# Up weights between the parts of a core's own tokens, and tokens transposed, copied and multiplied in parts of two tiles

## The chip, the cores and the metric

The program runs on the 8 cores of one Trainium2 chip, the same instructions on each, with no traffic between cores. A core has five engines with a queue of instructions each: TensorE (PE, with its weight loads shown as PEld), VectorE (DVE), ScalarE (ACT), GpSimd (POOL) and SyncE (SP, which here only issues DMAs). They are tied by semaphores. The metric is the device time of the slowest core, in microseconds.

## The reference

The input x is 8 sequences of 1,024 tokens of 256 numbers. After a layer norm, an attention-like part and a mixture of experts are added to x.

```python
xn = layernorm(x)
# attention: a decaying sum per head, RMS norm, output product
S = lam * S + k * v_t;  o_t = q . S            # lam = sigmoid(log_decay), one per head
o = o * rsqrt(mean(o*o) + 1e-6) * norm_weight;  attn = o @ o_w.T
# ffn: shared expert, and top-2 of 8 routed experts by groups
shared = (silu(xf @ sw1.T) * (xf @ sw3.T)) @ sw2.T
scores = softmax(xf @ w_gate.T);  # 2 of 4 groups, then 2 of 8 experts, with a bias
out = shared.at[flat_idx].add(routed_out)      # flat_idx: numbers of experts, so rows 0 to 7 alone
return x + attn + out
```

The routed results are added at the rows whose numbers are the chosen experts' numbers, so only the first 8 tokens get them. But the sums behind them go over all 8,192 tokens.

## The kernel before

Each core computes one sequence's output ("own" tokens, 8 tiles of 128 tokens) and one of the 8 routed rows. For that row it needs the router over all tokens.

Own tokens come in four parts of two tiles (`own`, 256 KB each). DVE computes each part's mean and variance (`layer_norm`), POOL the reciprocal root and the shift (`token_scale`), and ACT (parts 0 and 1) or DVE (parts 2 and 3) the normalised tiles `xn`. PE transposes them into PSUM (`transposes`), ACT copies them to SBUF as `xnt` (`copy_x`), in two halves of 512 tokens. From `xnt` PE makes the shared expert's up products (`up_part(i, m, n)`: half i, rows m, gate or up n, two products of 128x512 each with the weights `wup`), and DVE the decaying sum (`scan` into `e_sb`), whose squares (`e_squares` into `e_sq`) go through PE (`route_mean_squares`) into the same PSUM bank as the router's statistics.

The other cores' tokens come transposed, in seven pieces of 1 MB (`xt`). For each piece j PE makes router logits and sums (`route_x`), ACT squares it (`squares`), and PE sums the squares (`route_squares`). After piece 3 and after piece 7 ACT copies the bank (`copy_logits`), PE transposes it (`route_transposes`, batch 0 and 1), and DVE works through the routing of the batch, some 15 us of small instructions each. Behind that come the output products (`o_part`, `d_part`), the drains of their banks on ACT (`drain_o`, `drain_d`), the weight matrices of the routed row, its gathers and its sums.

The order on each engine is written out by hand. No scheduler changes it. SP's and ACT's queues issue the DMAs, in the order of the code. PE starts with products of ones with ones (`keep_clock`), whose result is not used. In the profile names, `pair` is PSUM.

Of the kernel before, what the change touches and what calls it, by code (L numbers as in the profile page):

```python
# [4 lines left out]
P = 128  # L5
CORES = 8
DIM = 256
KC = DIM // P
# [16 lines left out]
CLOCK_PRODUCTS = 14  # L25
# [19 lines left out]
OWN_TILES = NT * TT  # L45


def build(nc, x_t, x_own, x_row, small, w_up, w_down, w_o, w1, w2, w3, identity, consts, out_own, out_row):
# [13 lines left out]
    with ctx:  # L62
# [130 lines left out]
        tp = [[bank[0], bank[1]], [bank[2], bank[3]]]  # L193
# [4 lines left out]
        p_qk, p_wg, p_row = bank[6][:, 0:KC], bank[5][:, 0:EO], bank[2][:, 0:KC * E]  # L198
# [25 lines left out]
        esq_ready = sem("esq_ready")  # L224
# [57 lines left out]
        def _(pool):  # L282
# [22 lines left out]
            for i in range(OWN_PARTS):  # L305
                token_scale(i)
            G.memset(ws[:, :, 3 * E:SLOT], 0.0).then_inc(zeros_set, 1)
# [3 lines left out]
            G.tensor_tensor(row_shift[:, :], row_neg[:, :], row_rstd[:, :], ALU.mult).then_inc(row_step, 1)  # L311
            pool.wait_ge(ms_read, 1)
# [18 lines left out]
        def _(act):  # L331
# [3 lines left out]
            act.dma_start(cst[:, :], consts).then_inc(cst_in, 16)  # L335
# [35 lines left out]
            for i in range(OWN_PARTS // 2):  # L371
                act.wait_ge(ln_ready, i + 1)
                for t in range(OT * i, OT * i + OT):
                    A.activation(xn[:, t, :], own[:, t, :], ACT.Identity, bias=shift[:, t:t + 1],  # L374
                                 scale=rstd[:, t:t + 1]).then_inc(xn_ready[i], 1)
            copy_x(0)
            copy_x(1)
            squares(1)
            act.wait_ge(row_step, 6)
            A.activation(row_n[:, :], row[:, :], ACT.Identity, bias=row_shift[:, :], scale=row_rstd[:, :])\  # L380
                .then_inc(row_norm, 1)
            silu(0, 0)
            squares(2)
# [19 lines left out]
            act.wait_ge(power_set, 1)  # L403
            A.activation(silu_first[:, :], power[:, :], ACT.Silu)  # L404
# [15 lines left out]
            drain_o(0)  # L420
            act.wait_ge(row_h_tr, 1)
# [37 lines left out]
        def _(dve):  # L459
# [21 lines left out]
            def scan(i):  # L481
# [3 lines left out]
                for k in range(KC):  # L485
                    dve.wait_ge(xnt_ready, 2 * i + k + 1)
# [220 lines left out]
            V.memset(ones_b[:, :], 1.0).then_inc(ones_set, 1)  # L707
            dve.wait_ge(small_in, 16)
            done(V.tensor_tensor(qk[:, :], par[:, S_Q:S_Q + KC], par[:, S_K:S_K + KC], ALU.mult))
            layer_norm(0)  # L710
# [3 lines left out]
            layer_norm(1)  # L714
            layer_norm(2)
            layer_norm(3)

            def normalize(i):
                dve.wait_ge(ln_ready, i + 1)
                for t in range(OT * i, OT * i + OT):  # L720
                    V.tensor_scalar(xn[:, t, :], own[:, t, :], rstd[:, t:t + 1], shift[:, t:t + 1], ALU.mult, ALU.add)\
                        .then_inc(xn_ready[i], 1)

            normalize(2)
            dve.wait_ge(zeros_set, 4)
            dve.wait_ge(gate_mean, 1)
            done(V.tensor_copy(top[:, 0:EO], p_wg))
            for k in range(KC):
                done(V.tensor_tensor(wgx_blocks[:, k, :, 0:EO], wg[:, k, :].unsqueeze(1).to_broadcast([P, SLOTS, EO]),
                                     top[:, 0:EO].unsqueeze(1).to_broadcast([P, SLOTS, EO]), ALU.subtract))  # L730
            normalize(3)
# [6 lines left out]
            V.tensor_scalar(row_neg[:, :], row_mv[:, 0:1], -1.0, None, ALU.mult).then_inc(row_step, 1)  # L738
            dve.wait_ge(qk_sum, 1)
            done(V.tensor_copy(c_col[:, :], p_qk))  # L740
            done(V.tensor_copy(own_one_b[:, :], own_one))
            V.tensor_tensor(c_sq[:, :], c_col[:, :], c_col[:, :], ALU.mult).then_inc(params, 1)
            V.tensor_tensor(o_scale[:, :], c_col[:, :], par[:, S_NW:S_NW + KC], ALU.mult).then_inc(params, 1)
            scan(0)
# [91 lines left out]
        def _(pe):  # L836
            def transposes(i):
                at = OT * (i % 2)
                pe.wait_ge(xn_ready[i], OT)
                for k in range(KC):  # L840
                    for t in range(OT):
                        last = T.transpose(tp[i // 2][k][:, (at + t) * P:(at + t + 1) * P],  # L842
                                           xn[:, OT * i + t, k * P:(k + 1) * P], ident)
                    if at:
                        last.then_inc(tp_ready, 1)

            def up_part(i, m, n, parts=range(KC)):

                cols = slice(n * DIM + m * P, n * DIM + (m + 1) * P)
                for k in parts:  # L850
                    last = T.matmul(up[i][2 * m + n], wup[:, k, cols], xnt[:, i, k, :], start=(k == 0),  # L851
                                    stop=(k == KC - 1))
                if k == KC - 1:
# [22 lines left out]
            def route_mean_squares():  # L876
                pe.wait_ge(esq_ready, KC)
                for k in range(KC):
# [325 lines left out]
```

## Time and profile before

| | before |
|---|---|
| median of 3 runs (lowest to highest) | 80.39 us (80.08 to 80.72) |
| profiled execution, device time | 80.46 us |
| its span on the slowest core (core 7) | 78.7 us |
| spans of the 8 cores | 77.7 to 78.7 us |
| busy in the span: PE, DVE, ACT, POOL | 73.1, 58.0, 46.4, 9.5 us |
| granted TensorE clock, all cores | 1.000 |

The span goes from a core's first to its last instruction. The device time of the same execution is 1.8 us longer. Times in the rows are microseconds from the span's start, on core 7 unless another core is named.

### The profile page before, as it was taken

To read this page: it belongs to the slowest core of one execution; us is meant where nothing else is said; L and a number is where in the kernel's file an instruction comes from. 1 tells how busy PE (TensorE), PEld (TensorE's weight loads), DVE (VectorE), ACT (ScalarE), POOL (GpSimd) and SP (SyncE) were. 2 spreads that over 40 slices of the span, in tenths; PEclk is the share of its full clock that TensorE was granted. 3 is DMA by queue.
4 is the path that set the end of the run, shared out by engine and by line. 5 is a ranking of instruction groups with operands and counts; after the bars stand their busy time and mean duration, and the time that the engine had idled before them with its cause. 6 is when DMAs were issued, how large, how long until landed. Compare 5 with 4: busy or idle time off the path is not lost.

```text
span 78.7 us, 1924 instructions; the slowest of 8 cores (77.7 to 78.7 us)
## 1 busy us (share of the span) xinstructions
PE 73.1 (93%) x758; PEld 48.2 (61%) x758; DVE 58.0 (74%) x197; ACT 46.4 (59%) x67; POOL 9.5 (12%) x30
## 2 busy tenths in 40 slices
PE   3999989999997999999999997999989999999970
PEld 3999774564454544343553685728868777667760
DVE  2078787079999088999999899999989958993110
ACT  0245550799990699996077499243592655569300
POOL 6005753100000000700000110000420000000000
PEclk9999999999999999999999999999999999999999
DMA  0899999999999999679989700000000051032200
GB/s 5 228 196 256 311 298 327 321 362 362 331 317 333 317 360 325 253 222 294 296 242 335 221 21 4 0 0 0 0 0 12 0 212 54 0 133 70 71 9 1
DMA packets 4681, 13.96 MB, mean 177 GB/s; under 512 B 568, under 2 KB 832, under 8 KB 4544
## 3 DMA queue, kind: packets, MB, share of 16 engines
q1 hardware_dynamic: 4216, 13.63, 54.5%
q10 hardware_dynamic: 456, 0.21, 1.1%
q8 instruction: 6, 0.10, 0.5%
q14 instruction: 3, 0.02, 0.1%
HBM read 12.79 MB, written 1.05 MB: 176 GB/s over the span
## 4 chain that ended last, share of the span: by engine, by line
PE 41%; DVE 32%; DMA 11%; ACT 4%; issue 4%; SPq 2%; POOL 1%; POOLq 0%; DVEq 0%
PE pair L908 12%; DMA wup<-w_up 11%; PE pair L851 6%; DVE e_sb L488 6%; PE pair L1089 6%; PE pair L1074 4%; DVE xt L523 3%; PE pair L1058 2%; PE pair L1016 2%; PE pair L1039 2%; SPq L258 2%; DVE newton_t L578 2%; ACT L404 2%; DVE tok_rstd L580 2%; PE pair L931 2%
## 5 line engine op out<-in xcount | busy, mean ns | idle before, releaser
L851 PE MATMUL pair<-xnt,wup 128*128 128x512 f32 x32 | 16.0, 612 | 0.4 <-DMA wup<-w_up 0.4
L931 PE MATMUL pair<-ones 128*128 128x128 f32 x54 | 9.9, 352 | 1.3 <-DVE ones_b L707 1.3
L456 ACT ACTIVATE xt<-pair 128x1024 f32<-128x1024 f32 (+1 forms) x9 | 8.1, 929 | 3.8 <-PE pair L1074 3.8
L931 PEld LDWEIGHTS pair<-ones 128*128 128x128 f32 x54 | 9.1, 260 | 1.5 <-DVE ones_b L707 1.3
L851 PEld LDWEIGHTS pair<-xnt,wup 128*128 128x128 f32 x32 | 5.3, 189 | 5.5 <-issue 4.9
L908 PE MATMUL pair<-wo,e_sb 128*128 128x256 f32 x32 | 8.0, 389 | 0.4 <-ACT xt L411 0.4
L908 PE MATMUL pair<-wdn,xn 128*128 128x256 f32 x32 | 8.1, 392 | 0.0
L351 ACT ACTIVATE sq_b<-xt 128x2048 f32<-128x2048 f32 x4 | 7.4, 1901 | 0.0
L863 PE MATMUL pair<-xt,wgx 128*32 128x256 f32 x112 | 7.4, 382 | 0.0
L908 PEld LDWEIGHTS pair<-wo,e_sb 128*128 128x128 f32 x32 | 5.7, 190 | 1.7 <-ACT xt L411 0.8
L908 PEld LDWEIGHTS pair<-wdn,xn 128*128 128x128 f32 x32 | 5.7, 189 | 1.7 <-issue 0.8
L351 ACT ACTIVATE sq<-xt 128x2048 f32<-128x2048 f32 x3 | 5.6, 1906 | 0.0
L863 PEld LDWEIGHTS pair<-xt,wgx 128*32 128x32 f32 x112 | 3.3, 109 | 3.4 <-issue 1.5
L1089 PE MATMUL pair<-xt,ws 128*32 128x128 f32 x128 | 4.9, 278 | 0.0
L362 ACT ACTIVATE l_sb<-pair 128x512 f32<-128x512 f32 x2 | 1.2, 598 | 5.9 <-PE pair L863 5.9
L863 PE MATMUL pair<-sq_b,wsq 128*32 128x256 f32 x64 | 4.2, 380 | 0.0
L343 ACT ACTIVATE xnt<-pair 128x512 f32<-128x512 f32 x4 | 2.2, 596 | 3.3 <-PE pair L842 3.3
L411 ACT ACTIVATE xt<-pair,rms 128x256 f32<-128x256 f32 x6 | 2.5, 473 | 2.2 <-PE pair L908 2.2
L313 POOL TENSOR_TENSOR rms<-rms,power 128x8 f32<-128x8 f32 x1 | 1.6, 1635 | 17.7 <-DVE rms L528 17.7
L374 ACT ACTIVATE xn<-own,shift,rstd 128x256 f32<-128x256 f32 x4 | 2.2, 595 | 2.7 <-POOL shift L303 2.7
L1074 PE MATMUL pair<-a_blk,ws_tr_sb 64*128 64x256 f32 x32 | 3.8, 322 | 0.0
L1089 PEld LDWEIGHTS pair<-xt,ws 128*32 128x32 f32 x128 | 3.1, 109 | 1.1 <-issue 0.3
(179 smaller groups left out, 128.2 us busy)
## 6 DMA issues: line engine op xcount, KB each, us to landing
xt<-x_t SPq DMA_DIRECT2D x7, 1024.0 KB, 17.5
xt<-w SPq DMA_DIRECT2D x4, 512.0 KB, 6.3
own<-x_own SPq DMA_DIRECT2D x4, 256.0 KB, 5.2
sq<-w SPq DMA_DIRECT2D x1, 1024.0 KB, 11.6
out_own<-own SPq DMA_DIRECT2D x4, 256.0 KB
wup<-w_up SPq DMA_DIRECT2D x1, 512.0 KB, 8.9
wdn<-w_down SPq DMA_DIRECT2D x1, 256.0 KB, 20.6
wo<-w_o SPq DMA_DIRECT2D x1, 256.0 KB, 18.1
```

Of the source, the lines that this page charges most:

```text
L343: A.activation(xnt[:, i, k, :], tp[i][k], ACT.Copy).then_inc(xnt_ready, 1)
L351: A.activation(sq_of[a][:, :, h * HALF:h * HALF + HALF], xt[:, :, HALF * j:HALF * j + HALF], ACT.Square).then_inc(sq_ready, 1)
L411: A.activation(o_part_sb[:, n, :], o_bank[:, t * DIM:(t + 1) * DIM], ACT.Copy, scale=rms[:, at:at + 1])\
L456: A.activation(s_rows[:, n % ROW_BUFS, part], z[n % 2][:, part], ACT.Silu).then_inc(row_act_ready, 1)
L488: V.tensor_tensor_scan(e_sb[:, k, TILE * i:TILE * i + TILE], lam[:, k:k + 1].to_broadcast([P, TILE]), xnt[:, i, k, :], start, ALU.mult, AL ...
L523: V.scalar_tensor_tensor(e_sq[:, k, :], e_sb[:, k, :], c_sq[:, k:k + 1], e_sb[:, k, :], ALU.mult, ALU.mult).then_inc(esq_ready, 1)
L851: last = T.matmul(up[i][2 * m + n], wup[:, k, cols], xnt[:, i, k, :], start=(k == 0), stop=(k == KC - 1))
L863: last = T.matmul(to[:, halves, :], w[:, SLOT * slot:SLOT * slot + SLOT], groups[:, c, halves, :], start=(start and j == 0), stop=(stop an ...
L908: last = T.matmul(bank_of[:, t * DIM:(t + 1) * DIM], rows_of(t, k), w[:, k, :], start=(k == 0), stop=(k == KC - 1))
L931: T.matmul(bank[6][:, 0:P], ones[:, :], ones[:, :], start=True, stop=True)
L1074: last = T.matmul(z[n % 2][:, u * TILE + j * DIM:u * TILE + (j + 1) * DIM], ws_t[q][rows_u, at * P:(at + 1) * P], a_blk[rows_u, :, :].rear ...
L1089: last = T.matmul(p_acc[SLOT * c:SLOT * c + SLOT, :], ws[:, 8 * n + j, :], s_rows[:, n % ROW_BUFS, at * HID:(at + 1) * HID], start=(n == 0 ...
```

## The change

On SP the up weights are issued after the second part of own tokens, not after the fourth, and the constants `cst`, which ACT's queue used to issue, follow own tokens on SP's queue.

Each part of own tokens now has its own PSUM bank. ACT normalises tile 0 of parts 0, 1 and 3, DVE tile 1, and ACT both tiles of part 2. One ACT instruction copies a part (256 tokens, both halves of the width). The first up product is made in two halves of 256 tokens, each as soon as its part is copied. The second is begun before the transposes of part 2, and the third comes before the router products.

On DVE, the constants of the scan, the routed row's statistics and the gate's mean go between the layer norms, and the first scan comes before the head constants. The two halves of `e_sq` are added on DVE, so that PE multiplies them once; this product now comes last in its bank, and `copy_logits` waits for it. On ACT a table for silu is loaded at the start, and a later one moves behind `drain_o(0)`. There are fewer products of ones at the start.

```diff
-CLOCK_PRODUCTS = 14
+CLOCK_PRODUCTS = 12
+TOP_SETUP = 4
-        tp = [[bank[0], bank[1]], [bank[2], bank[3]]]
+        tp = [bank[i].rearrange("p (k n) -> p k n", k=KC) for i in range(OWN_PARTS)]
@@ sync
             for i in range(OWN_PARTS):
+                if i == 2:
+                    sp.dma_start(wup[:, :, :], w_up.rearrange("p (k n) -> p k n", k=KC)).then_inc(up_in, 16)
                 sp.dma_start(own[:, OT * i:OT * i + OT, :], x_ov[i]).then_inc(own_in[i], 16)
-            sp.dma_start(wup[:, :, :], w_up.rearrange("p (k n) -> p k n", k=KC)).then_inc(up_in, 16)
+            sp.dma_start(cst[:, :], consts).then_inc(cst_in, 16)
@@ scalar
             def copy_x(i):
-                for k in range(KC):
-                    act.wait_ge(tp_ready, 2 * i + k + 1)
-                    A.activation(xnt[:, i, k, :], tp[i][k], ACT.Copy).then_inc(xnt_ready, 1)
+                at = OT * P * (i % 2)
+                act.wait_ge(tp_ready, i + 1)
+                A.activation(xnt[:, i // 2, :, at:at + OT * P], tp[i], ACT.Copy).then_inc(xnt_ready, 1)
...
                 act.wait_ge(sq_routed, 2 * BATCHES[b][1] - 1)
+                act.wait_ge(ms_routed, 1)
...
+            act.wait_ge(power_set, 1)
+            A.activation(silu_first[:, :], power[:, :], ACT.Silu)
...
             router_exp(1)
-            act.wait_ge(power_set, 1)
-            A.activation(silu_first[:, :], power[:, :], ACT.Silu)
...
             drain_o(0)
+            A.activation(silu_first[:, :], power[:, :], ACT.Silu)
@@ vector, e_squares
+                dve.wait_ge(esq_ready, KC)
+                V.tensor_tensor(e_sq[:, 0, :], e_sq[:, 0, :], e_sq[:, 1, :], ALU.add).then_inc(esq_ready, 1)
@@ tensor
-            def up_part(i, m, n, parts=range(KC)):
+            def up_part(i, m, n, parts=range(KC), tokens=slice(0, TILE)):
...
             def route_mean_squares():
-                pe.wait_ge(esq_ready, KC)
-                for k in range(KC):
-                    for c in range(4):
-                        T.matmul(l_bank[SLOT * c:SLOT * c + SLOT, 0:SUB], wsq[:, STAT_AT:STAT_AT + SLOT],
-                                 e_sq[:, k, SUB * c:SUB * c + SUB], start=False, stop=False)
+                pe.wait_ge(esq_ready, KC + 1)
+                for c in range(4):
+                    last = T.matmul(l_bank[SLOT * c:SLOT * c + SLOT, 0:SUB], wsq[:, STAT_AT:STAT_AT + SLOT],
+                                    e_sq[:, 0, SUB * c:SUB * c + SUB], start=False, stop=True)
+                last.then_inc(ms_routed, 1)
...
-            keep_clock(6)
+            keep_clock(2)
             pe.wait_ge(ident_in, 16)
             transposes(0)
+            keep_clock(1)
             transposes(1)
-            keep_clock(3)
+            keep_clock(2)
             pe.wait_ge(up_in, 16)
             pe.wait_ge(xnt_ready, 1)
-            up_part(0, 0, 0, [0])
+            up_part(0, 0, 0, tokens=slice(0, TILE // 2))
+            pe.wait_ge(xnt_ready, 2)
+            up_part(0, 0, 0, tokens=slice(TILE // 2, TILE))
+            pe.wait_ge(setup, TOP_SETUP)
+            up_part(0, 0, 1, [0])
             transposes(2)
...
             route_x(3)
+            route_squares(3)
             route_mean_squares()
-            route_squares(3, stop=True)
```

The first place is SP's queue at the start. Before:

```order
L258 DMA own<-x_own 128x512 x4
L259 DMA wup<-w_up 128x1024
L261 DMA xt<-x_t 128x2x1024 x7
L262 DMA wdn<-w_down 128x512
L263 DMA wo<-w_o 128x512
```

SP's queue at the start now:

```order
L261 DMA own<-x_own 128x512 x2
L260 DMA wup<-w_up 128x1024
L261 DMA own<-x_own 128x512 x2
L262 DMA cst<-consts 128x221
L264 DMA xt<-x_t 128x2x1024 x7
```

The up weights have moved ahead of parts 2 and 3, and the constants have come in ahead of the pieces of `xt`.

PE at the same place, from the transposes of part 0 (`ident,xn`) to the first router products (`xnt,wgx`), before:

```order
L842 MATMUL pair<-ident,xn 128x128 x8
L931 MATMUL pair<-ones 128x128 x3
L851 MATMUL pair<-xnt,wup 128x512
L842 MATMUL pair<-ident,xn 128x128 x4
L851 MATMUL pair<-xnt,wup 128x512
L842 MATMUL pair<-ident,xn 128x128 x4
L851 MATMUL pair<-xnt,wup 128x512 x2
L954 MATMUL pair<-qk,cst 128x2
L872 MATMUL pair<-xnt,wgx 32x256 x8
```

PE at that place now:

```order
L860 MATMUL pair<-ident,xn 128x128 x4
L947 MATMUL pair<-ones 128x128 x2
L867 MATMUL pair<-xnt,wup 128x256 x4
L867 MATMUL pair<-xnt,wup 128x512
L860 MATMUL pair<-ident,xn 128x128 x4
L970 MATMUL pair<-qk,cst 128x2
L867 MATMUL pair<-xnt,wup 128x512
L860 MATMUL pair<-ident,xn 128x128 x4
L867 MATMUL pair<-xnt,wup 128x512 x2
L888 MATMUL pair<-xnt,wgx 32x256 x8
```

Three products' worth of up work now stands ahead of the transposes of part 2, where one stood; two more that stood behind the first router products stand ahead of them.

The second place is DVE from its last work on own tiles to the sum of squares, before (`e_sb` is the scan, `xt<-e_sb` its squares):

```order
L721 TENSOR_SCALAR xn<-own,rstd,shift 128x256 x2
L733 BN_STATS row_stats<-row 8x6
L735 BN_AGGR row_mv<-row_stats 8x2
L737 TENSOR_SCALAR row_var<-row_mv 8x1
L738 TENSOR_SCALAR row_neg<-row_mv 8x1
L740 COPY c_col<-pair 128x2
L741 CAST own_one_b<-cst 128x8
L742 TENSOR_TENSOR c_sq<-c_col 128x2
L743 TENSOR_TENSOR o_scale<-c_col,par 128x2
L488 SCALAR_TENSOR_TENSOR e_sb<-lam,xnt 128x512 x2
L488 SCALAR_TENSOR_TENSOR e_sb<-lam,e_sb,xnt 128x512 x2
L523 SCALAR_TENSOR_TENSOR xt<-e_sb,c_sq 128x1024 x2
```

DVE at that place now:

```order
L754 TENSOR_TENSOR wgx<-par,top 128x2x9 x2
L729 TENSOR_SCALAR xn<-own,mean_var,rstd 128x256
L503 SCALAR_TENSOR_TENSOR e_sb<-lam,xnt 128x512 x2
L759 COPY c_col<-pair 128x2
L761 CAST own_one_b<-cst 128x8
L762 TENSOR_TENSOR c_sq<-c_col 128x2
L763 TENSOR_TENSOR o_scale<-c_col,par 128x2
L503 SCALAR_TENSOR_TENSOR e_sb<-lam,e_sb,xnt 128x512 x2
L538 SCALAR_TENSOR_TENSOR xt<-e_sb,c_sq 128x1024 x2
L541 TENSOR_TENSOR xt<-xt 128x1024
```

The first scan no longer stands behind the head constants (`c_col`), and one instruction of 128x1024 has come in behind the squares.

The third place is ACT between the second batch's exponential (`prob`) and the first drains, before:

```order
L367 ACTIVATE prob<-prob 128x288
L404 ACT_TABLE_LOAD
L404 ACTIVATE silu_first<-power 128x1
L411 ACTIVATE xt<-pair,rms 128x256 x2
L422 ACTIVATE row_ht<-pair 128x64
L423 ACTIVATE row_rms<-pair 128x1
```

ACT at that place now:

```order
L372 ACTIVATE prob<-prob 128x288
L425 ACTIVATE xt<-pair,rms 128x256 x2
L435 ACT_TABLE_LOAD
L435 ACTIVATE silu_first<-power 128x1
L437 ACTIVATE row_ht<-pair 128x64
L438 ACTIVATE row_rms<-pair 128x1
```

The table load has moved behind the drain of the first output part.

## Rows read from the trace of the kernel before

**Rows 1.** The chain that ended last: start, length, what.

```profile
2.57 8.87 DMA wup<-w_up
```

**Rows 2.** Stretches: length; busy PE, PEld, DVE, ACT, POOL; clock, DMA share, GB/s.

```profile
11.48:27.06 15.58, 15.11 (x155) 7.74 (x156) 10.84 (x24) 10.09 (x11) 1.36 (x4) 1.00 1.01 336
27.06:57.30 30.24, 29.80 (x241) 17.24 (x240) 27.64 (x107) 20.71 (x33) 3.19 (x5) 1.00 0.55 171
57.80:73.90 16.10, 16.10 (x233) 11.97 (x233) 11.84 (x28) 10.28 (x16) 0.00 (x0) 1.00 0.18 67
```

**Rows 3.** DMA issues: count, size of each, median us from issue to landing.

```profile
cst<-consts ACTq DMA_DIRECT2D x1, 110.5 KB, 7.0
```

**Rows 4.** DVE in order of time: start, length, what, idle before and its releaser.

```profile
6.26 0.75 DVE L473 BATCH_NORM_STATS2 stats<-own 128x6 f32<-128x256 f32 x2 [0.28 <-DMA own<-x_own]
...
9.21 0.75 DVE L473 BATCH_NORM_STATS2 stats<-own 128x6 f32<-128x256 f32 x2 [0.44 <-DMA own<-x_own]
...
16.76 2.33 DVE L488 TENSOR_TENSOR_SCAN e_sb<-lam,xnt 128x512 f32<-128x512 f32 x2
...
21.70 2.48 DVE L523 SCALAR_TENSOR_TENSOR xt<-e_sb,c_sq 128x1024 f32<-128x1024 f32 x2
...
27.70 0.19 DVE L560 COPY newton_t<-pair 128x32 f32<-128x32 f32 x1 [2.05 <-PE pair L901]
...
60.39 1.22 DVE L498 TENSOR_TENSOR own<-own,xt 128x1024 f32<-128x1024 f32 x1
```

**Rows 5.** PE in order of time, front of the program; a product is two records.

```profile
9.80 0.66 PE L842 MATMUL pair<-ident,xn 128*128 128x128 f32 x4 [0.18 <-ACT xn L374]
...
11.48 1.13 PE L851 MATMUL pair<-xnt,wup 128*128 128x512 f32 x2 [0.36 <-DMA wup<-w_up]
12.45 0.60 PE L842 MATMUL pair<-ident,xn 128*128 128x128 f32 x4
...
14.18 1.88 PE L851 MATMUL pair<-xnt,wup 128*128 128x512 f32 x4
15.90 0.28 PE L954 MATMUL pair<-qk,cst 128*128 128x2 f32 x2
...
22.72 1.05 PE L863 MATMUL pair<-xt,wgx 128*32 128x256 f32 x16
24.23 1.07 PE L880 MATMUL pair<-xt,wsq 128*32 128x256 f32 x16 [0.47 <-DVE xt L523]
25.12 1.05 PE L863 MATMUL pair<-sq_b,wsq 128*32 128x256 f32 x16
...
27.06 0.60 PE L901 MATMUL pair<-ident,l_sb 128*128 128x128 f32 x4
```

**Rows 6.** PE in order of time, first output products.

```profile
44.24 1.99 PE L908 MATMUL pair<-wo,e_sb 128*128 128x256 f32 x8
46.07 0.50 PE L1004 MATMUL pair<-row_sq,avg 128*128 128x1 f32 x4
...
46.70 1.99 PE L908 MATMUL pair<-wdn,xn 128*128 128x256 f32 x8
49.14 1.99 PE L908 MATMUL pair<-wo,e_sb 128*128 128x256 f32 x8 [0.44 <-ACT xt L411]
```

**Rows 7.** ACT in order of time: squares, and the first output drain.

```profile
19.33 3.70 ACT L351 ACTIVATE sq_b<-xt 128x2048 f32<-128x2048 f32 x2
...
46.73 1.28 ACT L404 ACT_TABLE_LOAD   x1
...
48.25 0.84 ACT L411 ACTIVATE xt<-pair,rms 128x256 f32<-128x256 f32 x2
```

**Rows 8.** PE in order of time, products of ones at the start.

```profile
1.32 6.07 PE L931 MATMUL pair<-ones 128*128 128x128 f32 x28 [1.32 <-DVE ones_b L707]
...
7.60 1.58 PE L931 MATMUL pair<-ones 128*128 128x128 f32 x12
```

**Rows 9.** A stretch of core 3, columns as in rows 2.

```profile
7.90:11.30 3.40, 1.91 (x15) 1.55 (x14) 3.21 (x16) 2.16 (x5) 2.57 (x5) 1.00 1.02 331
```

More of the change, by code:

```diff
@@ L303, in token_scale @@
                 G.tensor_tensor(shift[:, at], neg_mean[:, at], rstd[:, at], ALU.mult).then_inc(ln_ready, 1)
-            for i in range(OWN_PARTS):
-                token_scale(i)
-            G.memset(ws[:, :, 3 * E:SLOT], 0.0).then_inc(zeros_set, 1)
+            token_scale(0)
+            token_scale(1)
             pool.wait_ge(row_step, 4)
@@ L370, in _, with normalize @@
             A.activation(lam[:, :], par[:, S_LD:S_LD + KC], ACT.Exp, scale=-1.0).then_inc(decay_exp, 1)
-            for i in range(OWN_PARTS // 2):
+            act.wait_ge(power_set, 1)
+            A.activation(silu_first[:, :], power[:, :], ACT.Silu)
+            def normalize(i, tiles):
                 act.wait_ge(ln_ready, i + 1)
-                for t in range(OT * i, OT * i + OT):
-                    A.activation(xn[:, t, :], own[:, t, :], ACT.Identity, bias=shift[:, t:t + 1],
-                                 scale=rstd[:, t:t + 1]).then_inc(xn_ready[i], 1)
+                for t in tiles:
+                    n = OT * i + t
+                    A.activation(xn[:, n, :], own[:, n, :], ACT.Identity, bias=shift[:, n:n + 1],
+                                 scale=rstd[:, n:n + 1]).then_inc(xn_ready[i], 1)
+            normalize(0, [0])
+            normalize(1, [0])
             copy_x(0)
             copy_x(1)
-            squares(1)
             act.wait_ge(row_step, 6)
@@ L381, in _ @@
                 .then_inc(row_norm, 1)
+            normalize(2, range(OT))
+            normalize(3, [0])
+            copy_x(2)
+            copy_x(3)
+            squares(1)
+            squares(2)
             silu(0, 0)
-            squares(2)
             squares(3)
@@ L707, in _, with normalize @@
             V.memset(ones_b[:, :], 1.0).then_inc(ones_set, 1)
+            def normalize(i, tiles):
+                dve.wait_ge(rstd_step, i + 1)
+                for t in tiles:
+                    n = OT * i + t
+                    V.tensor_scalar(xn[:, n, :], own[:, n, :], mean_var[:, n, 0:1], rstd[:, n:n + 1],
+                                    ALU.subtract, ALU.mult).then_inc(xn_ready[i], 1)
+            layer_norm(0)
+            layer_norm(1)
+            normalize(0, [1])
             dve.wait_ge(small_in, 16)
             done(V.tensor_tensor(qk[:, :], par[:, S_Q:S_Q + KC], par[:, S_K:S_K + KC], ALU.mult))
-            layer_norm(0)
+            normalize(1, [1])
             dve.wait_ge(decay_exp, 1)
@@ L738, in _ @@
             V.tensor_scalar(row_neg[:, :], row_mv[:, 0:1], -1.0, None, ALU.mult).then_inc(row_step, 1)
+            layer_norm(2)
+            dve.wait_ge(zeros_set, 4)
+            dve.wait_ge(gate_mean, 1)
+            done(V.tensor_copy(top[:, 0:EO], p_wg))
+            layer_norm(3)
+            for k in range(KC):
+                done(V.tensor_tensor(wgx_blocks[:, k, :, 0:EO], wg[:, k, :].unsqueeze(1).to_broadcast([P, SLOTS, EO]),
+                                     top[:, 0:EO].unsqueeze(1).to_broadcast([P, SLOTS, EO]), ALU.subtract))
+            normalize(3, [1])
+            scan(0)
             dve.wait_ge(qk_sum, 1)
             done(V.tensor_copy(c_col[:, :], p_qk))
+            dve.wait_ge(cst_in, 16)
             done(V.tensor_copy(own_one_b[:, :], own_one))
```

48 lines of the change are left out of this document (13 added, 35 removed).

## The prediction

> **What bounds the kernel now.** I read the chain that ended last first. After SP's issues it begins with the landing of the up weights, from 2.57 to 11.44 us, 11% of the span in one piece [rows 1]. There the reader is to see that PE's first useful product waits for it: PE starts it at 11.48, released by that DMA [rows 5]. Then I asked three stretches for busy times [rows 2]. From 11.48 to 27.06, where PE begins the transposes of the first routing batch, PE works 15.11 of 15.58 us. From there to 57.30 it works 29.80 of 30.24, and from 57.80 to 73.90 all of the time. So from the landing on, PE is the bound, and what moves the transposes at 27.06 moves the end, as long as no other engine steps in. DVE is next: 27.64 of 30.24 us in the middle stretch. But it starts its routing at 27.70, when those transposes are done [rows 4], and so it moves with them. Third I looked for PE's few waits: 0.47 us for DVE's squares at 24.23 [rows 5] and 0.44 us for ACT's drain at 49.14 [rows 6].
>
> **The front: what is late next.** The up weights now stand third in SP's queue. Before, the first 1.0 MB of that queue (four parts of own tokens at 256 KB) had landed at 9.2, when DVE stopped waiting for part 3 [rows 4], and 1.5 MB at 11.44 [rows 1]. By bytes, then, the up weights land at about 9.2, part 2 at 10.3 (half way) and part 3 at 11.4; these are estimates. Two parts of own tokens suffice for the first three up products, which need the weights and the first half's copies. From DVE's first work on part 1 (6.26 [rows 4]) to its transposes (9.80 [rows 5]) passed 3.54 us, through DVE, POOL and ACT. With one tile of part 1 on DVE this gets shorter, so the weights at 9.2 are no longer what PE waits for, and it begins near 10.2. A product takes 0.86 us (two between 14.18 and 15.90 [rows 5]); three are done at 12.8.
>
> The transposes of part 2 come next, and they are late: 10.3 plus the same 3.54 us (both of its tiles are on ACT, as part 1's were) is 13.84. PE idles about 1.0 us there. So the front hangs on part 2's landing, not on the weights' any more, and most of what the weights gain is given back. It assumes that DVE is through with part 1 and the small constants by 10.3; if not, part 2 is late by as much.
>
> **From the transposes of part 2 to the routing transposes.** Before, this took 12.45 to 27.06, 14.61 us [rows 5]. Two up products now stand ahead of it (minus 1.72). The squares' product goes once, not twice: it took 0.89 us (24.23 to 25.12), so minus 0.44. And the wait for DVE: the product at 22.72 and the next at 24.23 start 1.51 us apart, where the same sixteen records need 0.89, so 0.62 us is lost there [rows 5]. I take the wait as gone, and 11.83 us are left. The transposes then start at 13.84 + 11.83 = 25.67, 1.39 us earlier than at 27.06.
>
> Is the wait gone? Part 3 lands at 11.4. At 3.54 us at most, DVE could scan from 14.98. Before, from the first scan to the end of the squares passed 16.76 to 24.18, 7.42 us [rows 4]. The new sum of 128x1024 costs 1.22 us by the one addition of that shape, and the four head constants now lie between the scans, at some 0.19 us each as other small instructions of DVE [rows 4]. Together 14.98 + 7.42 + 1.22 + 0.76 = 24.4. PE asks for it after the third piece's squares, at 25.67 less an up product (0.86) and less 0.44, so at 24.4 as well. At this upper bound the wait is just covered, and part 3's second tile is now normalised on DVE beside ACT's, so it is ready sooner. Each microsecond by which part 3 is late beyond that is paid in full. The other cover is the third piece of `xt`. At 336 GB/s [rows 2] a piece takes 3.1 us, the third lands by about 11.44 + 9.4 + 0.3 for the constants' 110 KB = 21.1, ACT squares it in 1.85 [rows 7], and PE wants it 0.89 before 24.4, near 23.5: 0.5 us of room. On a core whose pieces land later, this room becomes a wait.
>
> The constants move to the other queue. Before, they were issued by ACT and landed after 7.0 us [rows 3], beside own tokens; now they come behind them. The Trainium skill, "DMA: Bandwidth & Descriptors", section on queues, rings and completion order, says that each DMA engine takes turns between the queues for which it has work. The rows agree, as the constants did not wait for the fourth part. By that rule own tokens would gain up to 110.5 KB at 336 GB/s, an estimate of 0.3 us, and the sum below would be 78.1.
>
> **The drain.** Before, PE began the second output part at 49.14. Its four products before that began at 46.70, and four of this shape need 1.83 (44.24 to 46.07 [rows 6]), so it lost 49.14 - 48.53 = 0.61 us to ACT's drain, which ran from 48.25 behind a table load at 46.73 [rows 7]. With the load behind the drain it runs 46.73 to 47.57 in the old clock, before PE asks. Gain 0.61. The load then ends near 49.1, and what follows it on ACT is asked for only after the second part's products, near 50.4. The silu table loaded at the start fills time in which ACT has no own tokens yet. Fewer products of ones cost nothing as time, since PE waits behind them.
>
> **Sum.** 1.39 + 0.61 = 2.0 us off the profiled execution's 80.46 gives 78.46; its time is 0.07 above the median, so the forecast is 78.5 us.
>
> **Rivals.** (A) Part 2 lands no sooner than the weights did, 11.44, because the slowest of many DMA engines decides and the weights' bytes are spread unevenly. For it: between 9.2 and 11.44 only 0.5 MB of the queue landed, 0.22 MB per us, while the DMAs moved 336 GB/s in the next stretch [rows 2], so later bytes were served in between. Then all shifts by 1.14 us: 79.6, and with part 3 late too 79.8. That is no change at the measurement's grain.
>
> (B) The clock. The first products of ones take 6.07 us for 28 records, later ones 1.58 for 12 [rows 8], 0.22 against 0.13 us each: the lower level of 1.2 GHz first, then 2.4. PE worked from 1.32 until about 7 before it rose. Now there are three products of ones, not nine, around the transposes, with waits between 7.5 and 10.2. If the clock fell there, PE's work after 10.2 would run at half rate until the next rise. If that takes as long as the first did, 5.7 us, half of it is lost, 2.85: 81.3, slower than before by 0.9. The point at which it turns slower is 4.0 us at the lower level, which eat up the 2.0. Against it: core 3 already waited so between 7.90 and 11.30, at 1.91 us of work in 3.40, and its clock stayed at 1.00 [rows 9]. The Trainium skill, "TensorE: Matmul & The Clock Gate", section on HAM oscillation, tells of kernels in which bursts of products between DMA waits fall back to the lower clock. By that rule this rival holds; core 3 speaks against it here.
>
> (C) The weights do not come earlier at all, since the engines take the queue's transfers mixed. Then the first product starts at 11.44, three end at 14.0, and part 2's transposes are 0.2 later: 78.7. It hardly matters, which is a check on the reasoning.
>
> (D) Part 2 lands at 9.7 or sooner, since the constants no longer run beside it: 77.9 or less, until DVE's earlier work holds it back.
>
> **How the numbers follow.** The forecast with 77.6 to 79.2 around it has 0.62; C, inside it, 0.06; A, with 79.2 to 80.2, 0.17; B 0.09; D below 77.6 0.06. The measurement can tell about 1% here, 0.8 us, so faster means under 79.6. That is the forecast, C, D and a quarter of A: 0.78. No change is the rest of A, 0.13, and slower is B, 0.09. The range from 77.5 to 80.1 leaves out B and most of D.
>
> **What would show it.** In the changed profile PE's first up product starts near 10.2 and is not released by a DMA. PE waits about 1 us before the transposes of part 2, with ACT as releaser. The mean squares' product (8 records) follows without a wait, the first routing transposes start near 25.7, and DVE's routing 0.6 us later. The second output part follows its predecessor without a wait. Wrong would be: part 2's transposes after 15 us, a wait for DVE ahead of the mean squares, or up products that take 1.7 us each.

## The result and the profile after

| | before | after |
|---|---|---|
| median (lowest to highest) | 80.39 us (80.08 to 90.54, 5 runs) | 78.86 us (78.11 to 80.02, 5 runs) |
| profiled execution, device time | 80.46 us | 78.86 us |
| its span, slowest core | 78.7 us (core 7) | 77.1 us (core 6) |
| spans of the 8 cores | 77.7 to 78.7 us | 75.6 to 77.1 us |

The ratio is 0.9744, with a 95% interval from 0.9699 to 0.9788: 2.6% faster, where 2.4% was forecast. Executions over 1.5% longer than the kernel's quickest on that chip, here those of 79.77, 80.02 and 90.54 us, are left out of every ratio. On another chip the same kernel, run again as an experiment, gave 0.978 (0.9732 to 0.9828).

The chain that ended last, of the changed kernel, starts in another place than before [rows 1] (start, length, what):

```profile
1.18 5.93 DMA own<-x_own
...
13.30 1.10 ACT xn L383 x2
```

It begins with a part of own tokens. VectorE shows which one on the slowest core, core 6 (answers to [rows 4]): the work on part 1, released by that DMA at 7.11 us, and the work on part 2 at 10.93, which follows other work of VectorE without a wait, though part 2 had landed at 9.34. One wait lies between the two, of 0.60 us for GpSimd's reciprocal root of part 1 (9.43).

```profile
7.13 0.75 DVE L488 BATCH_NORM_STATS2 stats<-own 128x6 f32<-128x256 f32 x2 [2.16 <-DMA own<-x_own]
...
8.35 0.41 DVE L729 TENSOR_SCALAR xn<-own,mean_var,rstd 128x256 f32<-128x256 f32 x1
...
9.43 0.41 DVE L729 TENSOR_SCALAR xn<-own,mean_var,rstd 128x256 f32<-128x256 f32 x1 [0.60 <-POOL rstd L303]
...
10.15 0.41 DVE L742 BATCH_NORM_STATS2 row_stats<-row 8x6 f32<-8x256 f32 x1
...
10.93 0.73 DVE L488 BATCH_NORM_STATS2 stats<-own 128x6 f32<-128x256 f32 x2
...
15.20 2.32 DVE L503 TENSOR_TENSOR_SCAN e_sb<-lam,xnt 128x512 f32<-128x512 f32 x2
...
23.03 1.23 DVE L541 TENSOR_TENSOR xt<-xt 128x1024 f32<-128x1024 f32 x1
...
26.83 0.19 DVE L577 COPY newton_t<-pair 128x32 f32<-128x32 f32 x1 [1.11 <-PE pair L917]
```

TensorE on that core, from the transposes of part 0 to the first routing transposes (answers to [rows 5]):

```profile
8.90 0.63 PE L860 MATMUL pair<-ident,xn 128*128 128x128 f32 x4 [1.42 <-DVE xn L729]
...
11.21 2.75 PE L867 MATMUL pair<-xnt,wup 128*128 128x256 f32 x10
14.44 0.66 PE L860 MATMUL pair<-ident,xn 128*128 128x128 f32 x4 [0.48 <-ACT xn L383]
...
23.83 1.05 PE L879 MATMUL pair<-sq_b,wsq 128*32 128x256 f32 x16
24.69 0.61 PE L895 MATMUL pair<-xt,wsq 128*32 128x256 f32 x8
25.23 1.12 PE L867 MATMUL pair<-xnt,wup 128*128 128x512 f32 x2
26.20 0.60 PE L917 MATMUL pair<-ident,l_sb 128*128 128x128 f32 x4
```

The reader is to see four things. No DMA releases the first up product at 11.21. The wait of 0.47 us for VectorE ahead of the mean squares is gone: VectorE's sum ends at 24.26 (23.03 and 1.23), and TensorE takes it at 24.69. A wait of 0.48 us for ScalarE has come in at 14.44. And a wait of 1.42 us for VectorE stands ahead of the transposes of part 0, though part 0 had landed at 3.64. In the changed order VectorE takes part 1's statistics (7.13) before it normalises the second tile of part 0 (8.35), so these transposes, too, wait for part 1.

The stretches that answer to the first two of [rows 2] say what the front gave (length; busy PE, PEld, DVE, ACT, POOL; clock, DMA share, GB/s):

```profile
11.21:26.20 14.99, 14.51 (x153) 8.06 (x152) 13.42 (x34) 10.84 (x14) 2.84 (x7) 1.00 1.00 336
26.20:55.60 29.40, 29.40 (x241) 17.28 (x240) 27.02 (x104) 20.58 (x33) 3.08 (x5) 1.00 0.57 185
```

From the first up product to the routing transposes passed 15.58 us before and 14.99 now. TensorE's work in it fell by 0.60, its idle time stayed (0.47 before, 0.48 now), and the stretch starts 0.27 earlier. That is 0.86 together, the routing transposes' move from 27.06 to 26.20. The drain gave 0.61, as the second output part shows (answer to [rows 6]), with the table load behind the drain on ScalarE (answer to [rows 7]):

```profile
45.84 1.99 PE L924 MATMUL pair<-wdn,xn 128*128 128x256 f32 x8
47.67 1.89 PE L924 MATMUL pair<-wo,e_sb 128*128 128x256 f32 x8
```

```profile
45.88 0.84 ACT L425 ACTIVATE xt<-pair,rms 128x256 f32<-128x256 f32 x2
46.74 1.28 ACT L435 ACT_TABLE_LOAD   x1
```

From the routing transposes to the second output part passed 22.08 us before (27.06 to 49.14) and 21.47 now (26.20 to 47.67). 0.86 and 0.61, and 0.13 behind it, make the 1.60 us between the two profiled executions.

The front differs from core to core. On core 0 part 1 landed at 4.45, so VectorE waited for part 2 (9.26), and TensorE for what followed from it; this core's routing transposes start at 24.57:

```profile
9.28 0.75 DVE L488 BATCH_NORM_STATS2 stats<-own 128x6 f32<-128x256 f32 x2 [0.72 <-DMA own<-x_own]
```

```profile
12.82 0.66 PE L860 MATMUL pair<-ident,xn 128*128 128x128 f32 x4 [0.82 <-ACT xn L383]
```

### The profile page after: what moved, and what is told of

It is laid out like the page before. It is cut to its first block, busy times and chain, and to the rows that moved or that the text cites. A ratio compares the mean times of both kernels' runs of the same rounds, so it can differ in the third digit from the quotient of the medians.

```text
span 77.1 us, 1896 instructions; the slowest of 8 cores (75.6 to 77.1 us)
## 1 busy us (share of the span) xinstructions
PE 70.5 (92%) x742; PEld 47.0 (61%) x742; DVE 59.1 (77%) x197; ACT 47.2 (61%) x69; POOL 9.5 (12%) x30
## 4 chain that ended last, share of the span: by engine, by line
PE 74%; DMA 8%; DVE 5%; POOL 4%; ACT 3%; issue 2%; SPq 1%; POOLq 0%; DVEq 0%
PE pair L924 17%; PE pair L879 16%; PE pair L867 16%; DMA own<-x_own 8%; PE pair L1106 6%; PE pair L1091 4%; PE pair L1075 2%; PE pair L1033 2%; PE pair L1056 2%; POOL rstd L303 2%; DVE stats L488 2%; PE pair L947 2%; ACT xn L383 1%; PE pair L860 1%; PE pair L888 1%
## 5 line engine op out<-in xcount | busy, mean ns | idle before, releaser
L867 PE MATMUL pair<-xnt,wup 128*128 128x512 f32 (+1 forms) x36 | 15.7, 559 | 0.0
L947 PE MATMUL pair<-ones 128*128 128x128 f32 x42 | 8.4, 362 | 1.3 <-DVE ones_b L724 1.3
L867 PEld LDWEIGHTS pair<-xnt,wup 128*128 128x128 f32 x36 | 6.1, 190 | 4.2 <-issue 4.0
L947 PEld LDWEIGHTS pair<-ones 128*128 128x128 f32 x42 | 7.5, 268 | 1.5 <-DVE ones_b L724 1.3
L488 DVE BATCH_NORM_STATS2 stats<-own 128x6 f32<-128x256 f32 x8 | 3.0, 414 | 4.6 <-DMA own<-x_own 4.6
L383 ACT ACTIVATE xn<-own,shift,rstd 128x256 f32<-128x256 f32 x5 | 2.9, 597 | 4.2 <-POOL shift L306 4.1
L860 PE MATMUL pair<-ident,xn 128*128 128x128 f32 x16 | 2.5, 281 | 2.4 <-DVE xn L729 1.4
L860 PEld LDWEIGHTS pair<-ident,xn 128*128 128x128 f32 x16 | 1.8, 140 | 4.1 <-ACT xn L383 2.3
```

Of the source, the lines that this page charges most:

```text
L383: A.activation(xn[:, n, :], own[:, n, :], ACT.Identity, bias=shift[:, n:n + 1], scale=rstd[:, n:n + 1]).then_inc(xn_ready[i], 1)
L488: V.bn_stats(stats[:, t, :], own[:, t, :]).then_inc(stat_step, 1)
L860: last = T.transpose(tp[i][:, k, t * P:(t + 1) * P], xn[:, OT * i + t, k * P:(k + 1) * P], ident)
L867: last = T.matmul(up[i][2 * m + n][:, tokens], wup[:, k, cols], xnt[:, i, k, tokens], start=(k == 0), stop=(k == KC - 1))
L947: T.matmul(bank[6][:, 0:P], ones[:, :], ones[:, :], start=True, stop=True)
```

## The experiments

All ratios are to the kernel before, run beside it on the same chip. Where a core's clock fell is read from its mean granted clock, below 0.99.

**The changed kernel again**, with no edit.

> The changed kernel once more, as the measure for the others of this chip. Theory: 0.972 to 0.977 of the kernel before. In two of its five timed executions core 1 ran at a mean clock of 0.978 and was some 2 us longer than the other cores; if that belongs to the kernel, one or two of five executions show such a core again, at about 0.978 and a span of 78 us. The rival says it belonged to that chip or core: then none does.

Measured: 79.20 us, ratio 0.978 (0.9732 to 0.9828). In its 11 executions here and above, 88 cores in all, the clock of five fell for a while. In the runs of before it fell on one core in 88 beside these, and on four in 96 on another chip. Two of the first five executions, 79.77 and 80.02 us, were made by such a core: core 1, 78.0 and 78.2 us at a mean clock of 0.978, while no other core took over 76.6. The profiled execution here has one too. Core 6 in three stretches, columns as above:

```profile
6.70:10.00 3.30, 1.84 (x15) 1.49 (x14) 2.28 (x11) 0.82 (x2) 0.98 (x2) 1.00 0.94 266
10.10:13.40 3.30, 3.25 (x12) 2.98 (x13) 3.06 (x17) 1.79 (x4) 1.62 (x4) 0.50 0.96 317
13.50:16.90 3.40, 3.40 (x16) 2.22 (x16) 2.79 (x6) 1.97 (x4) 1.35 (x3) 1.00 0.97 335
```

```profile
11.91 3.53 PE L867 MATMUL pair<-xnt,wup 128*128 128x256 f32 x10
15.27 0.60 PE L860 MATMUL pair<-ident,xn 128*128 128x128 f32 x4
```

In the first stretch TensorE waited for 44% of the time. Then the granted clock was 0.50, which is the level of 1.2 GHz, and the same ten records took 3.53 us where 2.75 is usual. The transposes of part 2 came at 15.27, 8.3 us after part 1 had landed (6.99); on core 4, at full clock, they came 7.3 us after it (6.70 and 14.04). So 3.3 us at the lower level cost this core 0.9 us, as the wait of 0.49 that core 4 has there took up part of it.

**More and fewer products of ones.** more_ones has 6, 3 and 3 products around the first transposes, and 14 for 12 at the program's start; no_ones has none around the transposes (the changed kernel 2, 1 and 2).

```
 more_ones: keep_clock(6) / transposes(0) / keep_clock(3) / transposes(1) / keep_clock(3)
 no_ones:                   transposes(0) /                 transposes(1)
```

> The changed kernel with the products of ones put back: 14 at the start, 6 before the first transposes, 3 after the first and 3 after the second transposes. Theory (the clock of a core falls at the front when PE has too little to do there, and costs some 2 us on that core): no core below 0.995 in any execution; the fastest time like the changed kernel's, or up to 0.3 us longer where the products stand in the way of the transposes. Rival (the low clock has nothing to do with these products): a core at 0.978 as often as in the changed kernel.

> The changed kernel without the five products of ones around the first transposes (the 12 at the start stay). Theory of the clock: a core near 0.978 in most executions, on several cores, the slowest core at 78 us or more, and the time 79.5 to 80.5, some 2 us above the changed kernel's fastest. Rival: no change in time, since PE waits there anyway.

Measured: more_ones 79.09 us, 0.9808 (0.9769 to 0.9846), with a fall on 1 core of 48. no_ones 79.09 us, 0.9793 (0.9744 to 0.9843), with a fall on 26 of 48. So these products do decide how often the clock falls. But 26 falls cost little in the time: the interval holds the changed kernel's 0.978. Two cores of the profiled execution of no_ones:

```profile
core 1: 75.7 us, clock 1.000
...
core 6: 77.9 us, clock 0.956
```

The time of more_ones cannot be told from the changed kernel's either. It may be that more ones cost what they save, as they delay the first up product where part 1 is early (the earliest is at 10.02 us, and at 8.72 in the changed kernel), but that is not shown.

**The table load back**, ahead of the first output drain in the changed kernel, and **the drain's part alone** in the kernel before.

```diff
@@ load_back, in the changed kernel
             router_exp(1)
+            A.activation(silu_first[:, :], power[:, :], ACT.Silu)
...
             drain_o(0)
-            A.activation(silu_first[:, :], power[:, :], ACT.Silu)
@@ before_drain, in the kernel before
             router_exp(1)
-            act.wait_ge(power_set, 1)
-            A.activation(silu_first[:, :], power[:, :], ACT.Silu)
...
             drain_o(0)
+            act.wait_ge(power_set, 1)
+            A.activation(silu_first[:, :], power[:, :], ACT.Silu)
```

> The changed kernel with the silu table load put back ahead of the first output drain. Theory: PE waits again before the second output part, and the time is 0.6 us longer than the changed kernel's (ratio to before near 0.984). Rival (DVE's routing is the bound from there on, so PE's wait is hidden): no longer than 0.2 us.

> The kernel before with one part of the change alone: the silu table load stands behind the first output drain. The forecast's term was 0.61 us; putting the load back in the changed kernel cost 0.7 to 0.9 us. Theory 1, the terms of front and drain simply add: the wait before the second output part is gone and the time is 0.6 us less, a ratio of 0.992 (0.990 to 0.994). Theory 2, the term is not free of the front, since in the kernel before VectorE or the pieces come next behind this wait: the wait moves on to a later output part and the ratio is above 0.996.

Measured: load_back 80.32 us, 0.9894 (0.9838 to 0.9951), 0.9 us more than the 0.978 of the unchanged kernel on the same chip. before_drain 79.75 us, 0.9906 (0.988 to 0.9932), 0.76 us less than before. In load_back the wait is there again (core 2), with the load and then the drain ahead of it on ScalarE:

```profile
48.41 1.99 PE L924 MATMUL pair<-wo,e_sb 128*128 128x256 f32 x8 [1.56 <-ACT xt L426]
```

```profile
46.01 1.28 ACT L419 ACT_TABLE_LOAD   x1
...
47.51 0.84 ACT L426 ACTIVATE xt<-pair,rms 128x256 f32<-128x256 f32 x2
```

In before_drain it is gone (core 7, answer to [rows 6]):

```profile
46.63 1.99 PE L908 MATMUL pair<-wdn,xn 128*128 128x256 f32 x8
48.46 1.89 PE L908 MATMUL pair<-wo,e_sb 128*128 128x256 f32 x8
```

Theory 1 holds: the drain's term stands by itself, in both kernels, and is worth 0.6 to 0.9 us. The upper figure holds more than the one wait: in load_back the wait is 0.43 to 0.48 us on four cores, but 1.13 to 1.56 on the four whose TensorE comes early, and in two of its executions in the ratio, 80.14 and 80.51 us, the slowest core was one whose clock had fallen.

**The squares summed on TensorE again**, with all sixteen records and no addition on VectorE.

```diff
@@ vector, e_squares
-                dve.wait_ge(esq_ready, KC)
-                V.tensor_tensor(e_sq[:, 0, :], e_sq[:, 0, :], e_sq[:, 1, :], ALU.add).then_inc(esq_ready, 1)
@@ tensor, route_mean_squares (shortened)
+                for k in range(KC):
+                    for c in range(4):
+                        last = T.matmul(..., e_sq[:, k, SUB * c:SUB * c + SUB], start=False, stop=(k == KC - 1))
```

> The changed kernel without DVE's addition of the two halves of the squares; PE multiplies both halves, 16 records in place of 8. Theory (PE is the bound there, the addition is covered): 0.4 us longer than the changed kernel. Rival (the addition of 1.2 us on DVE is what PE would wait for): the same time or up to 0.4 us shorter.

Measured: 79.07 us, 0.9787 (0.9742 to 0.9832), which the measured time cannot tell from the changed kernel. The trace can: from the mean squares to the routing transposes are 1.94 us here (below), and 1.51 in the changed kernel (24.69 to 26.20). The difference, 0.43, is the forecast's 0.44, and VectorE's addition, which this version lacks, was covered in the changed kernel.

```profile
24.30 1.05 PE L894 MATMUL pair<-xt,wsq 128*32 128x256 f32 x16
...
26.24 0.60 PE L916 MATMUL pair<-ident,l_sb 128*128 128x128 f32 x4
```

**The weights behind all own tokens**, as before, the rest as changed.

```diff
-                if i == 2:
-                    sp.dma_start(wup[:, :, :], ...)
                 sp.dma_start(own[:, OT * i:OT * i + OT, :], x_ov[i])
+            sp.dma_start(wup[:, :, :], ...)
             sp.dma_start(cst[:, :], consts)
```

> The changed kernel with the up weights issued after all four parts of own tokens again. Theory (the front hangs on own parts, not on the weights): the first up product starts 1.5 to 2 us later, near 10.5 to 11.3, three are done by 13.9, the transposes of part 2 follow without a wait, and the time is 0 to 0.5 us above the changed kernel's, 0.975 to 0.984 of the kernel before. Rival (the early weights carry the gain of the front): 1.2 us or more above the changed kernel's, 0.99.

Measured: 78.37 us, 0.9718 (0.9679 to 0.9758): not slower at all. The weights land at 9.7 to 10.3 on the eight cores, where they landed at 8.4 to 8.8 in the changed kernel, and part 2 at 6.6 to 7.2, not at 9.0 to 9.4. Yet core 4, the slowest, shows the same picture with part 2 landed at 7.12: VectorE takes part 2 only 3.8 us after part 1, and the transposes of part 2 come 7.3 us after VectorE took part 1.

```profile
6.46 0.76 DVE L487 BATCH_NORM_STATS2 stats<-own 128x6 f32<-128x256 f32 x2 [0.98 <-DMA own<-x_own]
...
10.26 0.73 DVE L487 BATCH_NORM_STATS2 stats<-own 128x6 f32<-128x256 f32 x2
```

```profile
13.78 0.66 PE L859 MATMUL pair<-ident,xn 128*128 128x128 f32 x4 [0.48 <-ACT xn L382]
```

So the earlier weights, with which the change begins, gain nothing that this measurement can tell, and part 2's landing is not what holds the slowest core.

**The weights ahead of part 1**, one place earlier still, to hold part 1 back; and the same with the wait filled by products of ones.

```diff
-                if i == 2:
+                if i == 1:                     # weights_second and second_ones
...
-            keep_clock(2)
+            keep_clock(14)                     # second_ones alone
             transposes(0)
-            keep_clock(1)
+            keep_clock(3)                      # second_ones alone
```

> The up weights are issued behind part 0 of own tokens, one place earlier than in the changed kernel; nothing else moves. Theory 1, the slowest core's front hangs on part 1 of own tokens through VectorE: part 1 then lands behind the weights, near 8.0 us instead of 4.4 to 7.1, and on each core the transposes of part 2 stand some 7.3 us behind that landing (7.11 to 14.44 on the slowest core of the changed kernel), so near 15.3, no core has 12.8 any more, and the slowest core loses 0.9 us: a ratio of 0.985 to 0.99. Theory 2, the forecast's own, the front hangs on part 2's landing: part 2 lands where it did, at 9.3, its transposes stay at 12.8 to 14.4, and the ratio stays at 0.974 to 0.978.

> The up weights behind part 0 of own tokens, as in weights_second, with 14 products of ones in place of two ahead of the transposes of part 0, in the 3.4 us in which TensorE waited there, and three in place of one behind them. Theory 1, two things made weights_second 3 us longer than the changed kernel: part 1 of own tokens, which lands at 8.4 to 8.9 us and holds every later step through VectorE, and the granted clock, which was 0.50 for 3.4 or 6.8 us on all cores behind that wait. With the clock kept, the transposes of part 2 stand 7.3 us behind the landing of part 1, at 15.7 to 16.2 and not at 16.3 to 17.8, no core has a lower clock, and the slowest core gains 1.6 us: a ratio near 0.999 (0.994 to 1.004). Theory 2, the lateness alone did it, and the clock's fall lies inside waits of TensorE: the transposes of part 2 stay at 16.3 to 17.8 and the ratio stays at 1.015 to 1.02.

Measured: weights_second 82.08 us, 1.0185 (1.0155 to 1.0214), slower than before. second_ones 80.81 us, 1.0049 (1.0019 to 1.0078). In weights_second part 1 lands at 8.4 to 8.9 and part 2 where it did (9.0 to 9.6), and the transposes of part 2, which stood between 12.5 and 14.4 on the eight cores, now stand between 16.3 and 17.8. So the landing of part 1 decides, and theory 2 of that run falls. It costs more than forecast. One reason is the clock, which fell on all 40 cores of the five executions in the ratio. Core 2, VectorE first, then TensorE, then two stretches:

```profile
8.78 0.75 DVE L488 BATCH_NORM_STATS2 stats<-own 128x6 f32<-128x256 f32 x2 [2.83 <-DMA own<-x_own]
...
12.58 0.73 DVE L488 BATCH_NORM_STATS2 stats<-own 128x6 f32<-128x256 f32 x2
```

```profile
10.55 1.09 PE L860 MATMUL pair<-ident,xn 128*128 128x128 f32 x4 [2.94 <-DVE xn L729]
...
13.67 4.26 PE L867 MATMUL pair<-xnt,wup 128*128 128x256 f32 x10
17.77 0.60 PE L860 MATMUL pair<-ident,xn 128*128 128x128 f32 x4
```

```profile
6.00:9.80 3.80, 1.61 (x12) 1.41 (x11) 0.99 (x4) 1.11 (x3) 0.90 (x2) 1.00 0.92 281
9.90:16.70 6.80, 6.15 (x22) 5.41 (x23) 5.28 (x27) 3.62 (x7) 3.86 (x9) 0.50 0.98 332
```

In second_ones the ones fill that wait, and no core's clock falls in the executions of the ratio. Core 7, whose part 1 landed last (at 8.96):

```profile
9.90:16.70 6.80, 5.39 (x32) 4.20 (x33) 5.24 (x29) 3.50 (x7) 3.65 (x9) 1.00 0.97 303
```

```profile
6.28 3.37 PE L947 MATMUL pair<-ones 128*128 128x128 f32 x28
...
13.06 2.75 PE L867 MATMUL pair<-xnt,wup 128*128 128x256 f32 x10
16.30 0.66 PE L860 MATMUL pair<-ident,xn 128*128 128x128 f32 x4 [0.49 <-ACT xn L383]
```

Here too the transposes of part 2 stand 7.3 us behind part 1's landing (16.30 less 8.96). The difference of the two ratios, 0.0136, is 1.1 us: that is the price of a fall on every core, with each ratio taken on a chip of its own. The rest against the changed kernel, 0.027 to 0.031 or 2.2 to 2.5 us, goes with part 1's lateness. Of it the profiled executions show 1.86 (16.30 against 14.44 on the slowest cores). I had expected 0.999 (0.994 to 1.004), so the size was somewhat low.

**The wait before part 2's transposes filled** with the second half of the second up product, alone and with more ones (4 and 3 for 2 and 1).

```diff
-            up_part(0, 0, 1, [0])
+            up_part(0, 0, 1)
             transposes(2)
...
-            up_part(0, 0, 1, [1])
```

> The changed kernel with the other half of the second up product (one product, 0.86 us) moved ahead of the transposes of part 2, where PE waited 0.5 to 1.0 us. Theory: the wait before these transposes is gone, and the time is 0.4 to 0.5 us shorter, near 0.970 of the kernel before, with DVE's sum of squares just in time. Rival (the front hangs on DVE's chain): PE waits for DVE ahead of the mean squares instead, and less than 0.15 us is gained.

> As the kernel with the moved up product, with 4 products of ones ahead of the first transposes (not 2) and 3 ahead of the second (not 1); 12 at the start as in the changed kernel. Theory of the clock: at most one core in 48 below 0.99, and the median within 0.3 us of the fastest execution, near 0.970 of the kernel before. Rival: cores below 0.99 as often as in the changed kernel, or the products delay the transposes and cost 0.3 us.

Measured: fill 78.37 us, 0.9704 (0.9661 to 0.9747); fill_ones 78.39 us, 0.9739 (0.9693 to 0.9785), with no fall on any of its 48 cores. The wait is gone from every core in fill, and on none of the 40 cores of its five executions in the ratio did the clock fall (core 4):

```profile
10.04 3.61 PE L867 MATMUL pair<-xnt,wup 128*128 128x256 f32 x12
13.49 0.60 PE L860 MATMUL pair<-ident,xn 128*128 128x128 f32 x4
```

On core 5, which is early, the third piece of `xt` and its squares then come next:

```profile
21.14 1.07 PE L879 MATMUL pair<-xt,wgx 128*32 128x256 f32 x16 [0.68 <-DMA xt<-x_t]
23.08 1.07 PE L879 MATMUL pair<-sq_b,wsq 128*32 128x256 f32 x16 [0.87 <-ACT sq_b L355]
```

**A version of the three together**: weights last, the wait filled, more ones.

> Three edits of the changed kernel that were measured apart are put together: the up weights issued behind all own tokens, the second half of the second up product ahead of the transposes of part 2, and four and three products of ones where two and one stood. Theory 1, the gains of the first two add (each about 0.5 us against the changed kernel): a ratio of 0.966 to 0.968, with no core at a lower clock and spans of at most 76.2 us. Theory 2, both take away the same wait, and the weights' landing near 10.0 then holds the first product: 0.970 to 0.973, as each of them gave alone.

Measured: 78.07 us (78.00 to 78.58), 0.9715 (0.9683 to 0.9746), no fall on 48 cores. The gains don't add: weights_last alone gave 0.9718 and fill alone 0.9704. The intervals of these three overlap those of the changed kernel's two runs (0.9744 and 0.978), so a gain of some half a per cent over it may be there and is not settled. What is visible is that its six executions lie within 0.6 us, where the changed kernel's first five spread over 1.9.

## Why the prediction was right, and where it was not

**The time and its sign** were right: 78.5 forecast, 78.86 measured. **The drain** came as worked out: 0.61 us in the trace, 0.76 when tried alone. **The stretch from part 2's transposes to the routing transposes** was forecast at 11.83 us and took 11.76 (14.44 to 26.20): the wait for VectorE is gone, the squares' product goes once, and VectorE's routing follows 0.63 us later. The eight cores agree: 11.75 or 11.76 us on six, and 12.1 on two, whose TensorE waits for ScalarE's squares, as the forecast had warned. **From VectorE's first work on part 2 to its transposes** passed 3.51 us (10.93 to 14.44), where 3.54 was taken.

**What failed is the step "part 2 at 10.3"**, and with it the front's term: 1.39 us forecast, 0.86 in the profiled executions. Two errors lay in it. First, part 2 landed at 9.0 to 9.4 on all cores, a microsecond sooner; part 3 at 9.8 to 10.2 (forecast 11.4), the weights at 8.4 to 8.8 (9.2). So the condition of rival D came true, to which I gave 0.06, though not its time of 77.9. More than half of that microsecond is a choice of core: the landings of before were read from core 7, where they came latest of the eight (9.19 for part 3 and 11.44 for the weights), where the medians are 8.70 and 10.67, which by bytes put part 2 at 9.7. Second, the sum assumed that VectorE is through with part 1 and the small constants by 10.3. On the slowest core it was not: part 1 landed at 7.11, where core 7 of before had started on it at 6.26, and 3.8 us of VectorE's queue stand between (0.60 of them the wait for GpSimd), so part 2 was held until 10.93. The earlier landing therefore gained this core nothing, and the forecast's mechanism, that the front hangs on part 2's landing, holds only on the cores where part 1 came early, such as core 0. That the time still came within 0.4 us is in part luck.

Across three kernels the transposes of part 2 follow part 1's landing by 7.3 us on the slowest or latest core at full clock: 7.33 on the changed kernel's core 6, 7.35 on core 4 of weights_last and 7.34 on core 7 of second_ones. The front of the slowest core hangs on part 1, through VectorE. TensorE's wait ahead of part 2's transposes was 0.5 there, not 1.0, because its up products began late themselves, at 11.21 instead of 10.2.

**The first reading of the profile was too narrow.** The chain of before began with the weights' landing, and I took that for the bound. It was one only by a little: with it out of the way, the first up product of the slowest core came 0.27 us sooner, and in weights_last, where they land 1.4 us later again, no loss can be seen. Rival C said that it hardly matters and put 0.2 us on it; the runs show not even that.

**Why own tokens landed earlier** is partly open. weights_last issues own tokens and weights in the order of before, with the constants behind them. The median of its eight landings is 8.05 us for part 3 and 9.99 for the weights (8.19 and 9.94 in the last version above). In the kernel before it was 8.70 and 10.67, and in before_drain, with the same queues, 8.61 and 10.31. So some 0.3 to 0.7 us may go with the constants' move, on different chips:

```profile
cst<-consts SPq DMA_DIRECT2D x1, 110.5 KB, 7.3
```

They still take 7.3 us from issue to landing (7.0 before [rows 3]), but now behind own tokens in SP's queue. By their bytes it would have been 0.3. The Trainium skill, "DMA: Bandwidth & Descriptors", section on queues, rings and completion order, has the engines take turns between queues by packets. The trace agrees with the turns: on core 7 of the kernel before, between 6 and 7 us, ACT's queue moved 81 packets beside 122 of SP's. Whether more was gained than bytes alone say is not settled, and the constants' move by itself was not run.

**Rival A** did not come about: part 2 landed well before 11.44. **Rival B**, the clock, came true more often than its 0.09 says, and cheaper. It fell on 5 of 88 cores, each time one, and such an execution was 0.7 to 1.9 us longer than the kernel's quickest on that chip; one without a fall was 0.8 us longer too. The price of 2.85 us was an upper end: on every core at once it cost 1.1 us (weights_second against second_ones). Waits of TensorE take up part of the slower work: in the stretch from 9.90 to 16.70 it idles 1.41 us at full clock and 0.65 at the lower level. Core 3 of the kernel before [rows 9] had shown that such a wait need not bring the fall, not that it can't. The Trainium skill, "TensorE: Matmul & The Clock Gate", section on HAM oscillation, tells of bursts between DMA waits that fall back; weights_second agrees, with 0.50 for 6.80 us behind a wait of 2.94.

**Which part gave what.** Of 1.8 to 2.1 us, the drain is worth 0.76 (alone) and the single sum of squares 0.43 (in the trace; in the measured time it does not show). The rest is the front's new order, with the constants' move in it; these two were not told apart.

## What to carry to other kernels

A chain that starts with a DMA names the transfer that was last on one core in one execution. Before pricing its removal, ask of each core what would have been ready next and when: here that was part 1 through VectorE, 0.3 us behind. Landings read from one core can be the latest of all; read several. Where a landing feeds a queue of small instructions on one engine, compare the distance from landing to use over several cores: here it was 7.3 us wherever part 1 was late and the clock full, and that told which of several landings holds a core. Look, too, for work that stands in the queue behind a wait it does not need, such as part 0's second tile behind part 1's statistics, or the small constants behind the 0.60 us for GpSimd; neither was tried the other way round here. Idle products in a wait of TensorE cost no time that these runs could tell as long as they fit into it (fill_ones against fill), and in second_ones they kept the clock from falling.

## What the runs showed of the hardware

The granted clock fell on single cores of a kernel whose other cores ran the same instructions at 1.000. How often depended on the work around the waits. Of the cores in each case it fell on 26 of 48 without the products of ones, on 5 of 88 with five of them (7 of 40 in five executions of load_back and 3 of 48 in squares_twice, whose front is almost the same), and on none of 96 in the two versions with nine and with the wait filled. With a wait of 2.2 to 3.9 us ahead of the transposes, as the profiled execution of weights_second shows it, it fell on all 40.

The second landing in one queue differed most from core to core: in the changed kernel's profiled execution part 1 landed between 4.4 and 7.1 us on the eight cores. The weights and part 2, behind it, spread over less than 0.5 us each (8.4 to 8.8 and 9.0 to 9.4).
